# Two row buffers in a Macaron block with a selective scan: the store of x1 behind the next x groups, the row load a chunk ahead, half the moments in the c groups

**Trace summary.** How to read it: one execution, slowest core, us unless ns; L and a number is a source line. 1 busy time by engine, 2 the same in 40 slices (tenths; PEclk the granted TensorE clock), 3 DMA queues, 4 the chain that set the end, 5 groups by cost and what they waited for, 6 DMA issues and landing times.

```text
span 2685.6 us, 52427 instructions; the slowest of 8 cores (2653.9 to 2685.6 us)
## 1 busy us (share of the span) xinstructions
PE 2534.2 (94%) x15336; PEld 1263.4 (47%) x15336; DVE 1905.4 (71%) x3427; ACT 1382.6 (51%) x2686; POOL 543.8 (20%) x1109
## 2 busy tenths in 40 slices
PE   4999999998999999999999999999878999999999
PEld 2445454544545454554545454454533444444444
DVE  4567768685877778687777868687567676676665
ACT  3575656564655656565565656566543332332330
POOL 2123222232222222232222222222220000000000
PEclk9999999999999999999999999999988999999999
DMA  8965666757566656647555564645765766756644
GB/s 147 201 140 136 145 132 142 156 123 154 138 152 158 142 130 151 168 124 166 144 126 136 138 151 133 162 128 140 219 182 162 231 190 187 239 178 210 214 131 126
DMA packets 431237, 425.15 MB, mean 158 GB/s; under 512 B 328304, under 2 KB 361200, under 8 KB 421232
## 3 DMA queue, kind: packets, MB, share of 16 engines
q1 hardware_dynamic: 395680, 251.89, 37.1%
q0 software_dynamic: 35280, 169.92, 25.0%
HBM read 222.54 MB, written 159.38 MB: 142 GB/s over the span
## 4 chain that ended last, share of the span: by engine, by line
PE 56%; DVE 19%; DMA 11%; issue 7%; ACT 3%; SPq 2%; DVEq 1%; POOL 1%; ACTq 0%; POOLq 0%
PE pb L862 15%; PE pb L848 14%; PE pb L803 12%; DVE acc L1263 12%; PE pb L831 8%; DMA xtm<-sp_xc 3%; DMA sp_x<-xb 3%; PE pb L932 2%; DVE bs L1196 2%; PE pb L936 2%; DMA wr<-sp_wbc 1%; SPq L582 1%; DVE bs L1153 1%; ACT acc L1033 1%; DMA uF<-ut 1%
## 5 line engine op out<-in xcount | busy, mean ns | idle before, releaser
L1263 DVE SCALAR_TENSOR_TENSOR acc<-xp,kfc,acc 128x512 f32<-128x512 bf16 x768 | 571.6, 749 | 124.3 <-ACT acc L1033 45.5
L803 PE MATMUL pb<-uF,wx 128*128 128x512 bf16 x2048 | 478.4, 382 | 29.9 <-ACT acc L1033 18.0
L803 PE MATMUL pb<-uF,wz 128*128 128x512 bf16 x2048 | 485.3, 380 | 0.0
L831 PE MATMUL pb<-xc,wr 128*128 128x512 bf16 x2048 | 456.4, 382 | 17.2 <-DMA wr<-sp_wbc 17.2
L848 PE MATMUL pb<-wf,xtm 128*128 128x512 bf16 x1536 | 352.6, 379 | 0.5 <-DVE xb L1250 0.4
L803 PEld LDWEIGHTS pb<-uF,wx 128*128 128x128 bf16 x2048 | 199.4, 98 | 282.6 <-issue 51.5
L831 PEld LDWEIGHTS pb<-xc,wr 128*128 128x128 bf16 x2048 | 199.0, 98 | 250.4 <-issue 25.3
L803 PEld LDWEIGHTS pb<-uF,wz 128*128 128x128 bf16 x2048 | 193.8, 98 | 221.1 <-issue 14.6
L862 PE MATMUL pb<-wz,xc 128*128 128x512 bf16 x1024 | 225.1, 382 | 5.6 <-DVE xc L1452 5.6
L862 PE MATMUL pb<-wz,wx 128*128 128x512 bf16 x1024 | 228.1, 384 | 1.8 <-DVE wx L1452 1.8
L1044 ACT ACTIVATE xc<-acc 128x512 bf16<-128x512 f32 x256 | 161.0, 629 | 128.2 <-DVE acc L1263 126.1
(11 more groups left out here) (144 smaller groups left out, 3135.5 us busy)
## 6 DMA issues: line engine op xcount, KB each, us to landing
wr<-sp_wbc POOLq DMA_DIRECT2D x120, 512.0 KB, 6.0
sp_xc<-xc SPq DMA_DIRECT2D x64, 512.0 KB, 3.6
sp_y<-xc SPq DMA_DIRECT2D x64, 512.0 KB, 6.0
sp_z<-zst SPq DMA_DIRECT2D x120, 256.0 KB, 2.2
sp_x<-xb SPq DMA_DIRECT2D x16, 1024.0 KB, 7.9
wx<-sp_y POOLq DMA_DIRECT2D x8, 2048.0 KB, 10.8
wx<-sp_z POOLq DMA_DIRECT2D x8, 2048.0 KB, 9.8
xc<-sp_y POOLq DMA_DIRECT2D x8, 2048.0 KB, 10.2
```

Source lines behind the costliest of these rows:

```text
L803: mm = e.matmul(pb[:], w_[:, lo:lo + 128], uF[:, k * CH:(k + 1) * CH], start=(k == 0), stop=(k == KD - 1))
L831: mm = e.matmul(pb[:], wr[:, lo + k * 128:lo + (k + 1) * 128], xc[m % 2][:, k * CH:(k + 1) * CH], start=(k == 0), stop=(k == KI - 1))
L1263: e.scalar_tensor_tensor(out=acc[ot % 2][:], in0=xp[:, lo + k:lo + k + CH], scalar=cw[:, ot * 4 + k:ot * 4 + k + 1], in1=acc[ot % 2][:], o ...
```

**Timings so far.**

- time, median of 3 runs (lowest, highest): 2797.66 us (2750.34, 2825.07)
- time of the profiled execution: 2687.18 us
- its span; all cores: 2685.6 us; 2653.9 to 2685.6 us
- mean granted TensorE clock, the 8 cores: 0.986 to 0.991
- PE busy: 2534.2 us (94%)
- DVE busy: 1905.4 us (71%)
- ACT busy: 1382.6 us (51%)
- POOL busy: 543.8 us (20%)
- DMA mean rate: 158 GB/s

**Task.**

```python
x = x + 0.5 * ln(x) @ B.T                      # first half step; this is x1
u = ln(x)
xi = silu(causal_conv4(u @ Wx.T)); z = u @ Wz.T  # 2048 channels
b, c = xi @ Wb.T, xi @ Wc.T                    # 8 heads x 64 states
dt = softplus(xi @ Wdt.T + b_dt)
y = ssd_scan(xi, b, c, dt, -exp(log_a)) + d * xi
y = (y - mean) / sqrt(var + eps)               # per sequence and head, over all rows
x = x + (y * gn_w + gn_b) * silu(z) @ Wout.T   # x2
x = x + 0.5 * ln(x) @ B.T                      # second half step
```

**Change tried.**

`xb` gets twice the columns; chunk `m` uses the half `m % 2`. The store of x1 of chunk `m` moves from its place ahead of the c groups of `m - 1` to behind the x group 1 of chunk `m`. The load of the rows of `m + 2` moves from the c groups of chunk `m` to behind its x group 8 (for `m` = 0 it stays), and waits for the store and the second layernorm of chunk `m` alone, not of `m + 1`. Of the moments of the next rows, those of the first two tiles of 128 rows move to the c groups 0 and 1 of the chunk before; the x groups 8 to 11 keep the other two tiles. In chunk 1 all moments stay in x groups 4 to 11.

```diff
-        if kind == "x" and 0 < m < NM - 1 and 4 <= ot < 12:
+        if kind == "x" and m > 0 and ot == 1:
+            out.append(("x1st", m))
+        if kind == "x" and 0 < m < NM - 2 and ot == 8:
+            out.append(("x0", m + 2))
+        if kind == "x" and 0 < m < NM - 1 and (4 if m == 1 else 8) <= ot < 12:
             out.append(("L1h", m + 1, (ot - 4) // 2, ot % 2))
...
     if m == 0:
-        out += [("x1st", 1), ("R2", 1, 1), ("P2", 1, 0)]
+        out += [("R2", 1, 1), ("P2", 1, 0)]
     elif nxt:
         out += [("R2", m + 1, 1), ("N2", m + 1, 2), ("T2", m + 1, 2),
-                ("N2", m + 1, 3), ("T2", m + 1, 3), ("x1st", m + 1)]
+                ("N2", m + 1, 3), ("T2", m + 1, 3)]
     out += [("c", m, 0)] + late[3] + gate[4] + sq[4:5]
+    if 0 < m < NM - 2:
+        out.append(("L1", m + 2, 0))
...
     out += [("c", m, 1)] + gate[5] + sq[5:6]
+    if 0 < m < NM - 2:
+        out.append(("L1", m + 2, 1))
...
-    if m + 2 < NM:
-        out.append(("x0", m + 2))
+    if m == 0:
+        out.append(("x0", 2))
     out += [("c", m, 3)] + gate[7] + sq[7:8]
...
-        xb = ST("xb", [128, NT * D], BF16)
+        xb = ST("xb", [128, 2 * NT * D], BF16)
...
                 elif kind == "x1st":
                     m = s[1]
                     e.wait_ge(sem["x1"], 8 * (m + 1))
-                    e.dma_start(out=sp_x1[m], in_=xb[:]).then_inc(sem["x1_st"], 16)
+                    lo = m % 2 * NT * D
+                    e.dma_start(out=sp_x1[m], in_=xb[:, lo:lo + NT * D]).then_inc(sem["x1_st"], 16)
...
                 if kind == "x0":
                     m = s[1]
-                    e.wait_ge(sem["x1_st"], 16 * m)
-                    e.wait_ge(sem["u2"], 4 * m)
-                    e.dma_start(out=xb[:].rearrange("p (a b) -> p a b", a=NT),
+                    lo = m % 2 * NT * D
+                    if m > 1:
+                        e.wait_ge(sem["x1_st"], 16 * (m - 1))
+                        e.wait_ge(sem["u2"], 4 * (m - 1))
+                    e.dma_start(out=xb[:, lo:lo + NT * D].rearrange("p (a b) -> p a b", a=NT),
```

More of the change, by code:

```diff
@@ L1187, in dve_prog @@
                         e.wait_ge(sem["u1"], 4 * m)
-                    dve_stats(e, xb, tt * D, bs1, mv1, tt, "mv1", nst)
+                    dve_stats(e, xb, m % 2 * NT * D + tt * D, bs1, mv1, tt, "mv1", nst)
                 elif kind == "L1h":
@@ L1195, in dve_prog @@
                         e.wait_ge(sem["u1"], 4 * m)
+                    lo = m % 2 * NT * D + tt * D + hf * 512
                     e.bn_stats(out=bs1[:, tt * 12 + hf * 6:tt * 12 + hf * 6 + 6],
-                               in_=xb[:, tt * D + hf * 512:tt * D + (hf + 1) * 512]
+                               in_=xb[:, lo:lo + 512]
                                ).then_inc(sem["lns"], 1)
@@ L1209, in dve_prog @@
                         e.wait_ge(sem["u2"], 4 * m)
-                    dve_stats(e, xb, tt * D, bs2, mv2, tt, "mv2", nst)
+                    dve_stats(e, xb, m % 2 * NT * D + tt * D, bs2, mv2, tt, "mv2", nst)
                 elif kind == "L3":
@@ L1222, in dve_prog @@
                     q = kind[1]
+                    lo = m % 2 * NT * D if kind != "N3" else 0
                     if kind == "N1":
@@ L1240, in dve_prog @@
                     e.tensor_scalar(out=ut[:, tt % 2 * D:(tt % 2 + 1) * D],
-                                    in0=src[:, tt * D:(tt + 1) * D],
+                                    in0=src[:, lo + tt * D:lo + (tt + 1) * D],
                                     scalar1=mvt[:, 2 * tt:2 * tt + 1],
@@ L1247, in dve_prog @@
                     tt, nh = divmod(q, 2)
-                    sl = slice(tt * D + nh * 512, tt * D + (nh + 1) * 512)
+                    lo = m % 2 * NT * D + tt * D + nh * 512
+                    sl = slice(lo, lo + 512)
                     e.wait_ge(sem["big"], NBIG[s] + 1)
```

**Estimate beforehand.** The prediction took TensorE to bound the kernel, idle only about 6% of the span. Terms of -6, -11 and +3 us gave about 2783 us from 2797.66, lowered to 2778 us for run spread; 8 times in 10 between 2735 and 2812.

**Outcome.** Change in run time: -0.95%.

The changed kernel takes 0.9905 of the time of the kernel before (95% interval 0.989 to 0.9919). On the profiled execution of before, 2687.18 us, that is 25.5 us less (21.8 to 29.6); on the median of 2797.66 us it is 2771 us. The raw median after the change was 2662.81 us (2659.77 to 2986.05, 7 runs); it cannot be set beside 2797.66 us, because five of seven runs of the kernel before were in the chip's slower state (2750 to 2909 us, against 2680 and 2687 us), and the ratio compares fast runs only. The profiled execution after the change took 2662.01 us, its slowest core 2660.4 us.

The account below looks back on a forecast made before the run.

Parts of the forecast that it names:

- sum of -14 us: Whole kernel: -6 us for GpSimd's hold, -11 us at the scan, +3 us for moved transfers; near 0.5%.
- VectorE had waited only 0.31 us: Halo columns before the x groups: removing GpSimd's wait saves 0.3 to 0.7 us a chunk, 13 chunks, about 6 us.
- stays mostly: X groups: TensorE's 18.0 us wait for ScalarE's first tap mostly remains, as VectorE still takes three taps a tile.
- The gain at the scan: Scan start: VectorE, with four moment halves fewer, arrives earlier; 8 to 14 us of TensorE's 18.2 us state wait returns.
- the c groups absorb the moved moments: C groups: moments fill VectorE's 1.26 us idle per group; some 3 us is caught up, nothing lands on TensorE.
- The charge of 3 us for the moved load: X stretch: store and load of rows join the xc store and transposes, for which TensorE waits 15.3 us; costs 3 us.
- its way to a longer time: X groups: the row load delays halo columns and scan transposes 1 to 3 us a chunk, 30 us in all, giving 2828 us.

**Why the prediction was right in its direction and off in three of its terms.**

The forecast was 2778 us, about 0.7% less, from a sum of -14 us. By the ratio of 0.9905 the kernel takes 2771 us, and 25.5 us less on the profiled execution of 2687 us. The direction was right, and that the change stays within 2%, and so was the place: TensorE's waits in the x groups and at the start of the scan. But the gain was put too low, and its parts had the wrong sizes. The forecast also lies 5 us below its own sum because the runs of before were spread, not because of anything in the kernel; that this brought it nearer to the result is luck.

**The main cause** is two separate gains that add up. First, GpSimd was held by the store of x1 before it could issue a load, and handed the first halo columns of a chunk (the last three columns of the chunk before, which the convolution needs) late to VectorE; with this hold alone removed the kernel took 0.9951 of its time (0.9934 to 0.9968), and TensorE's wait for ScalarE's first tap, which follows VectorE, fell from 16.9 to 5.1 us (4.7 in another execution; all such sums are means of the eight cores). Second, VectorE did moments among the taps and came late to the scan; with four of eight moment halves left out of the kernel before, and nothing else changed, it took 0.9945 (0.9923 to 0.9966), and the wait for the state fell from 18.6 to 9.8 us while the tap stayed at 17.3. The product of the two ratios is 0.9896, and the whole change measured 0.9905. Each leaves the other's wait alone.

**The step that failed most: "VectorE had waited only 0.31 us" for the halo, and the first-tap wait "stays mostly".** The forecast took 0.3 to 0.7 us a chunk, 6 us in all, from one chunk, which it read rightly. The hold alone was worth 13 us (8.6 to 17.7 by the interval). The wait is uneven: VectorE waits for the halo in only 7 to 12 places of a core, for up to 4.8 us. Another chunk of the kernel before, same core:
```profile
413.77 0.78 POOL L635 DMA_DIRECT2D xb<-x  x1 [7.91 <-DMA sp_x<-xb]
...
415.06 0.20 POOL L677 COPY xp<-halo 128x3 bf16<-128x3 bf16 x1
415.39 0.19 POOL L681 COPY halo<-xp 128x3 bf16<-128x3 bf16 x1
415.45 4.85 DVE L1263 SCALAR_TENSOR_TENSOR acc<-xp,kfc,acc 128x512 f32<-128x512 bf16 x6 [3.53 <-POOL xp L677]
...
421.49 0.81 PE L803 MATMUL pb<-uF,wx 128*128 128x512 bf16 x3 [1.72 <-ACT acc L1033]
```
Here the hold is 7.91 us, then come the issue of the load, of a weight load and the copy, and VectorE's first tap starts 3.53 us late. The kernel gives TensorE four banks of lead, and it feels this 6 us later, as a wait of 1.72 us for ScalarE, which waits for VectorE. The row of this instruction over the whole span had the sum (us busy, mean ns, then idle us and what ended it):
```profile
L1263 DVE SCALAR_TENSOR_TENSOR acc<-xp,kfc,acc 128x512 f32<-128x512 bf16 x768 | 571.6, 749 | 124.3 <-ACT acc L1033 45.5 <-POOL xp L677 19.6 <-ACT xp L1029 2.1
```
VectorE waited 19.6 us for GpSimd's copies on this core, 13.3 as the mean of eight: that number, and not one chunk's 0.31 us stretched to 13 chunks, is of the size of the first gain.

That the wait for ScalarE's first tap "stays mostly, as VectorE still takes three taps a tile" was the wrong reading of the same rows. With the hold gone 4.7 and 5.1 us are left, which is the most that VectorE's three taps can account for; the other 12 us were its late start. The Trainium skill, on the page "TensorE: Matmul & The Clock Gate", section "Architectural detail: the array is 16× 32×32, not 1× 128×128", says that ScalarE and VectorE are strict first-in-first-out, and GpSimd so on each of its own cores; the trace agrees, as the copies at 415.06 stood behind a wait of 7.91 us that had nothing to do with them.

**The gain at the scan: 8 to 14 us forecast, 6.6 measured.** The mechanism was right: fewer moments among the taps let VectorE arrive earlier at the state update for which TensorE waits. Without the change's other parts it is 8.8 us (18.6 to 9.8), inside the forecast. About 1.1 us went to the moments in the c groups: left out there, the state wait was 10.9 instead of 12.0. The other 1.1 us fits the collision below. That the c groups absorb the moved moments was right but for these 1.1 us and 1.3 us at the first tap.

**The charge of 3 us for the moved load: about the right size, at another place.** The forecast charged it, together with the store of x1, for the transposes for which TensorE waits; its way to a longer time had it delay GpSimd's copies too. Neither showed: VectorE waits for GpSimd 0.9 us in all, and TensorE's wait for the transposed xc went from 15.7 to 13.5 us. The store of x1 did not move into the x groups at all: it is issued some 5 us ahead of them before and after. What the load delays is a store of z, so that the size came out near is luck. SyncE's queue in the same chunk, before and after the change, on the slowest core of each:
```profile
320.33 5.58 SPq L534 DMA_TRANSPOSE xtm<-sp_xc  x1
326.14 0.40 SPq L516 DMA_DIRECT2D sp_z<-zst  x1
```
```profile
320.63 14.26 SPq L542 DMA_TRANSPOSE xtm<-sp_xc  x1
334.99 0.51 SPq L524 DMA_DIRECT2D sp_z<-zst  x1
```
After the change GpSimd issues the load of rows at 315.64 us in this chunk, 5 us ahead of the transpose that SyncE issues at 320.63; a store of weights stands behind it, as it stood there before. The transpose holds SyncE's queue for 14.26 us instead of 5.58 (9.7 to 14.3 us on the eight cores, 2.9 to 7.5 before), and the store of z stands behind it. The waits of the 50 us around it, in which the first row is VectorE's, the second ScalarE's and the last TensorE's:
```profile
DVE acc L1277 <- ACT acc L1044: 7.2, 5, 5.1
...
ACT zst L1064 <- DMA sp_z<-zst: 5.8, 1, 5.8
...
PE pb L943 <- DVE S L1423: 2.8, 1, 2.8
```
So the late store stops ScalarE 5.8 us (second row), ScalarE stops VectorE's tap 5.1 us (first row), and VectorE comes late to the scan, where TensorE waits 2.8 us (last row); before the change it waited 1.2 us there. After the change the two cores that wait longest for stores of z (12.7 and 18.2 us) also wait longest for the state (15.3 and 16.2 us; the other six 10.0 to 12.5).

ScalarE's wait for stores of z was 6.8 to 10.9 us in all four kernels that load in the x groups and at most 0.2 us in the four that load in the c groups, whatever else they had. The load alone doesn't do it. The store of weights is issued in the chunks 2 to 9 only, and the traces of before and after hold all four cases. This is the time for which the transpose behind x group 10 held SyncE's queue, as the median over the eight cores, and ScalarE's wait for stores of z in these chunks, as their mean:

| | transpose | wait for z |
|---|---|---|
| no load, no store of weights (before, chunks 10 to 13) | 2.2 us | 0 |
| store of weights alone (before, chunks 2 to 9) | 4.0 us | 0 |
| load alone (after, chunks 10 to 13) | 6.2 us | under 0.1 us |
| both (after, chunks 2 to 9) | 9.8 us | 9.1 us |

So each slows the transpose, and it is nearly only with both that the transpose is slow enough to stop ScalarE (in chunk 1, where the load stands alone too, ScalarE waits 0.5 us). Moving one of them away was not tried. In the chunks around (290 to 650 us) the state wait with all moments in the x groups was 6.0 us with the load there and 3.4 us with the load in the c groups, means of eight cores: that is the price, near 2.6 us, and the later chunks show next to none. The Trainium skill, page "DMA: Bandwidth & Descriptors", section "Issuing engines are not separate DMA queues", says that transfers started by ScalarE, SyncE and GpSimd run on the same 16 DMA engines and interleave; the trace agrees, since with transfers of GpSimd's ahead of it a transpose of SyncE's takes 9.8 us instead of 2.2.

**What stays open.** TensorE's waits for DMA (`wr`, `xtm`) fell by 6.9 us from before to after. One kernel, profiled in two executions, gave 12.1 and 13.4 us for `wr` and 15.8 and 13.9 for `xtm`, so part of this is the scatter of single executions, and with the four halves left out, where no transfer was moved, they were lower by 4.6 us too. The four kernels that load in the x groups have 10.3 to 12.3 us for `wr`, the other four 12.1 to 15.0: a gain of a few us from taking the load away from the weight loads of the c groups is possible, and not shown.

**What to carry to other kernels.**

When an engine that issues transfers also prepares operands, every wait in its queue is a wait of its consumers: look for a wait of a copy on a helper engine behind a DMA that it doesn't need, and size it from the sum over the span and over all cores, not from one chunk, since it follows the landing time of a transfer. Where TensorE has banks of lead, a late start of the evicting engine shows as a wait for another engine, groups later; remove the start's delay before counting the evicting engine's own work as the bound. A transfer moved to a quieter stretch must be checked against the queue that runs there in order: here a transpose got slower, behind two transfers together and not behind one, and the store behind it stopped ScalarE. And a step that is moved in a common list moves in time only if its engine has steps of its own between the two places.

**What the runs showed of the hardware that was not expected.**

- The transpose from DRAM behind x group 10 held SyncE's queue for 2.2 us (median) with neither transfer of GpSimd's issued just ahead of it, 4.0 us with a store of weights, 6.2 us with a load of rows and 9.8 us with both; in one chunk it was 14.26 us, and a 256 KB store behind it waited for all of that. Over the span the transposes of this kind took 1.2 to 13.2 us before the change and 1.3 to 14.5 us after, on the slowest core.
- The store of x1 (1 MB), issued right behind four transposes, held GpSimd for 5.35 and 7.91 us in two chunks, and VectorE's first tap came 0.31 and 3.53 us late behind it.
